# First layer of a two-layer transformer: expert rows fetched through a token table instead of scattered, and deeper rings of row and result buffers

**Profile.** One profiled execution on the slowest core, in us unless ns is written; L12 is line 12 of the kernel. 1 busy time (PEld: TensorE's weight loads), 2 busy tenths in 40 slices (PEclk: granted clock), 3 DMA queues, 4 the chain that ended last, 5 costly groups with the idle time before them and its releaser, 6 DMA issues.

```text
span 1484.7 us, 30180 instructions
## 1 busy us (share of the span) xinstructions
PE 1235.5 (83%) x9504; PEld 621.7 (42%) x9505; DVE 1041.0 (70%) x1867; ACT 863.9 (58%) x1427; POOL 377.3 (25%) x425
## 2 busy tenths in 40 slices
PE   6289999999999999999971499289997999899881
PEld 3022222222222222233260388145556433788860
DVE  7599999999999999999352144669996400344438
ACT  5068888888888888888860145422226444344443
POOL 5100000000000000000414444066650276244443
PEclk9579999999999999999995699589998999999996
DMA  5200000000000000014373122500000011122233
GB/s 177 101 23 23 23 19 14 15 23 23 23 23 23 23 18 13 17 29 163 94 127 69 47 60 56 190 1 0 1 0 1 16 49 54 41 59 58 57 92 114
DMA packets 54968, 72.68 MB, mean 49 GB/s; under 512 B 8556, under 2 KB 42604, under 8 KB 54360
## 3 DMA queue, kind: packets, MB, share of 16 engines
q1 hardware_dynamic: 45544, 50.12, 10.6%
q0 software_dynamic: 8464, 20.96, 5.6%
q10 hardware_dynamic: 864, 0.26, 0.1%
HBM read 41.66 MB, written 29.34 MB: 48 GB/s over the span
## 4 chain that ended last, share of the span: by engine, by line
PE 51%; ACT 15%; issue 11%; DVE 7%; DMA 6%; POOL 6%; SPq 1%; ACTq 1%; DVEq 1%; POOLq 0%
PE sums L798 14%; ACT xa L1127 11%; PE pair L768 7%; PE pair L821 7%; DMA routed_outputs<-arena,home 4%; PE pair L951 4%; PE pair L1006 4%; PE pair L1040 3%; PE pair L1032 3%; PE pair L962 3%; POOL arena L713 3%; POOL sorted_rows L681 2%; DVE arena L1311 2%; ACT o_rows L1081 1%; PE turn L782 1%
## 5 line engine op out<-in xcount | busy, mean ns | idle before, releaser
L1311 DVE TENSOR_REDUCE arena<-pair 128x2 f32<-128x1024 f32 x512 | 610.4, 1221 | 47.4 <-PE pair L768 34.3
L1127 ACT ACTIVATE xa<-pair 128x1024 f32<-128x1024 f32 x512 | 519.3, 1021 | 110.4 <-PE pair L821 101.9
L798 PE MATMUL sums<-xa,arena 128*32 128x256 f32 x4096 | 327.7, 392 | 11.8 <-ACT o_rows L1081 9.4
L768 PE MATMUL pair<-arena 48*128 48x512 bf16 x1024 | 203.3, 395 | 45.8 <-DMA arena<-split_parts 19.8
L1198 ACT ACTIVATE arena<-pair,arena 128x128 f32<-128x128 f32 x440 | 125.4, 368 | 186.1 <-PE pair L951 186.1
L821 PE MATMUL pair<-arena 50*128 50x512 bf16 x1024 | 200.5, 388 | 2.2 <-DVE arena L1311 1.7
L951 PE MATMUL pair<-arena 128*128 128x128 f32 x880 | 127.7, 290 | 25.2 <-DVE arena L1509 19.3
L689 POOL DMA_INDIRECT routed_outputs<-arena,home x110 | 105.0, 954 | 171.3 <-DVE arena L1513 168.0
L798 PEld LDWEIGHTS sums<-xa,arena 128*32 128x32 f32 x4096 | 80.9, 108 | 155.3 <-issue 145.5
L611 POOL CAST arena<-arena 128x16 bf16<-128x16 f32 x32 | 6.3, 197 | 510.0 <-DVE arena L1319 510.0
L821 PEld LDWEIGHTS pair<-arena 50*128 50x128 bf16 x1024 | 49.1, 92 | 197.9 <-issue 115.5
(11 more groups left out here) (210 smaller groups left out, 1317.2 us busy)
## 6 DMA issues: line engine op xcount, KB each, us to landing
arena<-sorted_rows SPq DMA_DIRECT2D x112, 64.5 KB
sorted_rows<-xb POOLq DMA_DIRECT2D x4, 1548.0 KB, 16.0
arena<-split_parts SPq DMA_DIRECT2D x64, 96.0 KB
arena<-routed_outputs SPq DMA_DIRECT2D x24, 256.0 KB, 2.9
w_s<-in_w SPq DMA_DIRECT2D x2, 2064.0 KB, 7.9
arena<-split_parts SPq DMA_DIRECT2D x64, 64.0 KB
w_s<-in_w SPq DMA_DIRECT2D x2, 2048.0 KB, 12.5
split_parts<-xa SPq DMA_DIRECT2D x8, 384.0 KB, 3.8
```

Of the source, the lines that this page charges most:

```text
L768: last = mm(pairs[pair][:, u, :], q_rows[r][at, t, m * P:(m + 1) * P], k_rows[r][at, t, half * BLOCK:(half + 1) * BLOCK], start=True, stop ...
L798: last = mm(sums_bank[VPAD * h:VPAD * (h + 1), cols], v_quad[r][:, kt, h, :], probs[:, (2 * a + t) % 4, u, cols], start=kt == 0 and part = ...
L1127: nc.scalar.activation(probs[:, (2 * a + t) % 4, :, :].rearrange("p u n -> p (u n)"), pairs[score_pair(first, 2 * a + t)][:, :, :].rearran ...
L1311: nc.vector.tensor_reduce(half_max[r][:, m, 2 * t:2 * t + 2, half:half + 1], pairs[pair][:, :, :], AX.X, ALU.max, negate=True)\
```

**Old kernel.**

- time, median of 3 runs: 1487.05 us (1484.96 to 1490.82)
- the profiled execution: its time, and the span of its trace: 1486.48 us, 1484.7 us
- busy in the span: TensorE, VectorE, ScalarE, GpSimd: 1235.5, 1041.0, 863.9, 377.3 us
- granted TensorE clock, mean of the span: 0.927
- GpSimd in layer 0: first scatter issued, first result store issued, last result store issued: 793.50, 846.11, 930.84 us
- GpSimd in layer 1: first result store issued, last result store issued: 1276.11, 1435.94 us
- stretch 1290 to 1360 us of layer 1: result stores issued: 31 (one per 2.26 us)
- VectorE, one routing step over 128x256 f32 (line L1469, at 791.51 us): 0.42 us
- TensorE, first transpose of layer 0's expert tiles: 837.30 us

**Computes.**

```python
x = _layernorm(x + attn0(x))            # 4 x 1024 x 128, 16 heads
# switch block of layer 0
t = x.reshape(-1, 128)
route_prob = softmax(t @ switch_w + switch_b)
routes = argmax(route_prob)
for e in range(8):
    h = gelu(t @ w1[e] + b1[e])          # 128 -> 512
    y = h @ w2[e] + b2[e]                # 512 -> 128
    out = where(routes == e, y, out)
x = _layernorm(x + out * max(route_prob))
x = _layernorm(x + linear_attn1(x))
# block of layer 1: the two best of 8 experts, weighted, and 2 shared experts
x = _layernorm(x + moe1(x) + shared1(x))
```

**Patch.** In layer 0 nothing is scattered. SyncE stores the normed rows to DRAM in token order, with a row of zeros ahead (`x1_d`). VectorE makes one-hot masks of each token's row within its expert tile (`in_row`) and of its expert tile times its token number (`token_in`), TensorE adds their products over the 32 token tiles (`list_tokens`), and the result is a table, 128 rows by 40 expert tiles, of token numbers. Each expert tile is fetched by GpSimd with an indirect transfer by a column of this table, up to four tiles ahead, and stored by another column; a fetch and a store take turns in GpSimd's queue. Layer 1 keeps its scatter and its loads by SyncE. In both layers there are four `xs` and four `ys` buffers in place of two, and in layer 1 eight buffers of destinations. The rest of the diff, left out here, removes the first layer's padding rows in DRAM and passes the new tensors.

```diff
 TILE_SET = 4
+HOMES = 2 * TILE_SET
+XS_RING = 4
+LISTED = RTILES[0] + 1
+ONE_HOTS = 4
 LOOK = TILE_SET + 2
 TABLE = tuple(n + LOOK for n in RTILES)
...
         max_store = [sb(f"max_store{r}", [P, BLOCK]) for r in range(RING)]
+        listing = [max_store[0][:, 0:P]] + [max_store[0][:, P + n * LISTED:P + (n + 1) * LISTED] for n in range(5)]
+        row_no, list_no, dump_no = listing[0:3]
+        fetch_at, put_at = (m.bitcast(I32) for m in listing[3:5])
+        token_no = listing[5][:, 0:TILES]
         max_rows = [m[:, :].bitcast(BF16)[0:2 * GROUP, :] for m in max_store]
         o_rows = [sb(f"o_rows{h}", [P, BLOCK]) for h in range(HALVES)]
...
         tile_ef, tile_ep, tile_eq = (part(TABLE[1])[0:1, :] for _ in range(3))
+        pos_tile = part(TILES).bitcast(I32)
+        pos_tilef, pos_row = part(TILES), part(TILES)
+        in_list, token_in = (part(TILES * LISTED).rearrange("p (t n) -> p t n", t=TILES) for _ in range(2))
+        in_row = v_all[:, :].rearrange("p (t n) -> p t n", t=TILES)
+        unused, dump_at = part(LISTED), part(LISTED)
...
-        xs, xsT, ys = ([part(n) for p in range(2)] for n in (ROW, D, D))
+        xs = [part(ROW) for p in range(XS_RING)]
+        xsT = [part(D) for p in range(2)]
+        ys = [part(D) for p in range(TILE_SET)]
...
+        xs_in = [landed(f"xs_in{l}_", ("pool", "sp")[l], 1, XS_RING) for l in range(2)]
...
-        y_stored = [landed(f"y_stored{l}_", "pool") for l in range(2)]
+        y_stored = [landed(f"y_stored{l}_", "pool", 1, TILE_SET) for l in range(2)]
...
-            def expert_rows(l):
-                sp.wait_ge(scattered[l].sem, scattered[l].done(SLOTS[l] - 1))
-
-                def load(j, p):
-                    sp.wait_ge(xs_out[l].sem, xs_out[l].reuse(j))
-                    sp.dma_start(xs[p], xs_d[l][bass.ds(j * P, P), :]).then_inc(xs_in[l][p].sem, 16)
-
-                load(0, 0)
-                load(1, 1)
-                with sp.Fori(0, RTILES[l] // 2) as m:
-                    for p in range(2):
-                        load(2 * m + 2 + p, p)
+            sp.wait_ge(const_step, CONSTS)
+            sp.dma_start(x1_d[0:1, :], zeros[0:1, :]).then_inc(x1_stored, 16)
+            for g in range(BLOCKS):
+                sp.wait_ge(normed[0].sem, normed[0].done(g))
+                sp.wait_ge(first_normed[0].sem, first_normed[0].done(g))
+                sp.dma_start(x1_d[1 + g * BLOCK:1 + (g + 1) * BLOCK, :].rearrange("(t p) d -> p t d", p=P),
+                             xa_rows[:, g * BT:(g + 1) * BT, 0:D]).then_inc(x1_stored, 16)
+
+            def sorted_rows():
+                sp.wait_ge(scattered.sem, scattered.done(SLOTS[1] - 1))
+
+                def load(j, r):
+                    sp.dma_start(xs[r], xs_d[bass.ds(j * P, P), :]).then_inc(xs_in[1][r].sem, 16)
+
+                for r in range(XS_RING):
+                    load(r, r)
+                with sp.Fori(1, (RTILES[1] + 1) // XS_RING) as m:
+                    for r in range(XS_RING):
+                        sp.wait_ge(xs_out[1].sem, xs_out[1].done(XS_RING * (m - 1) + r))
+                        load(XS_RING * m + r, r)
 
             def load_outputs(l):
 
-                for p in range(2):
-                    sp.wait_ge(y_stored[l][p].sem, y_stored[l][p].done((RTILES[l] - 1 - p) // 2))
+                for r in range(TILE_SET):
+                    sp.wait_ge(y_stored[l][r].sem, y_stored[l][r].done((RTILES[l] - 1 - r) // TILE_SET))
...
-                for s in range(SLOTS[l]):
+            for to, pattern, base, step in ((row_no, [[1, P]], 0, 0), (list_no, [[1, LISTED]], 0, 0),
+                                            (token_no, [[P, TILES]], 1, 1), (dump_no, [[P, LISTED]], DUMP + 1, 1)):
+                nc.gpsimd.iota(to, pattern, base=base, channel_multiplier=step, allow_small_or_imprecise_dtypes=True)\
+                    .then_inc(numbered, 1)
+
+
+            def scatter():
+
+                for s in range(SLOTS[1]):
                     if s:
-                        pool.wait_ge(scattered[l].sem, scattered[l].done(s - 1))
+                        pool.wait_ge(scattered.sem, scattered.done(s - 1))
                         set_homes(s)
                     pool.wait_ge(home_set, 1 + s)
                     pool.sem_inc(waited[1], 1)
                     for t in range(TILES):
-                        nc.gpsimd.indirect_dma_start(xs_d[l], bass.IndirectOffsetOnAxis(pos[s][:, t:t + 1].bitcast(U32), 0),
-                                                     xa_rows[:, t, :], None).then_inc(scattered[l].sem, 16)
-
-            def store_experts(l):
+                        nc.gpsimd.indirect_dma_start(xs_d, bass.IndirectOffsetOnAxis(pos[s][:, t:t + 1].bitcast(U32), 0),
+                                                     xa_rows[:, t, :], None).then_inc(scattered.sem, 16)
+
+            def fetch_experts():
+
+                def fetch(j):
+                    if j >= XS_RING:
+                        pool.wait_ge(xs_turned[0].sem, xs_turned[0].done(j - XS_RING))
+                    pool.sem_inc(waited[1], 1)
+                    nc.gpsimd.indirect_dma_start(xs[j % XS_RING][:, 0:D], None, x1_d,
+                                                 bass.IndirectOffsetOnAxis(fetch_at[:, j:j + 1].bitcast(U32), 0))\
+                        .then_inc(xs_in[0][j % XS_RING].sem, 16)
+
+                def put(j):
+                    pool.wait_ge(y_ready[0].sem, y_ready[0].done(j))
+                    pool.sem_inc(waited[1], 1)
+                    nc.gpsimd.indirect_dma_start(ys_d, bass.IndirectOffsetOnAxis(put_at[:, j:j + 1].bitcast(U32), 0),
+                                                 ys[j % TILE_SET], None).then_inc(y_stored[0][j % TILE_SET].sem, 16)
+
+                for j in range(XS_RING):
+                    fetch(j)
+                pool.wait_ge(fetch_step, 4)
+                for j in range(RTILES[0]):
+                    put(j)
+                    if j + XS_RING < LISTED:
+                        fetch(j + XS_RING)
+
+            def store_experts():
+                l = 1
 
                 def store(j, k):
                     pool.wait_ge(y_ready[l].sem, y_ready[l].done(j))
                     pool.sem_inc(waited[1], 1)
-                    nc.gpsimd.indirect_dma_start(ys_d, bass.IndirectOffsetOnAxis(home[k % TILE_SET][:, 0:1].bitcast(U32), 0),
-                                                 ys[k % 2], None).then_inc(y_stored[l][k % 2].sem, 16)
-
-                sets, left = divmod(RTILES[l] - 1, TILE_SET)
+                    nc.gpsimd.indirect_dma_start(ys_d, bass.IndirectOffsetOnAxis(home[k % HOMES][:, 0:1].bitcast(U32), 0),
+                                                 ys[k % TILE_SET], None).then_inc(y_stored[l][k % TILE_SET].sem, 16)
+
+                rounds, left = divmod(RTILES[l] - 1, HOMES)
                 store(0, 0)
-                with pool.Fori(0, sets) as m:
-                    for k in range(1, 1 + TILE_SET):
-                        store(TILE_SET * m + k, k)
+                with pool.Fori(0, rounds) as m:
+                    for k in range(1, 1 + HOMES):
+                        store(HOMES * m + k, k)
                 for k in range(1, 1 + left):
-                    store(TILE_SET * sets + k, k)
-
-            pool.wait_ge(pad_zeroed, 16 * pads)
-            pool.wait_ge(route_step[0], PLACE_STEP[0])
-            scatter(0)
-            store_experts(0)
+                    store(HOMES * rounds + k, k)
+
+            pool.wait_ge(x1_stored, 16 * (BLOCKS + 1))
+            pool.wait_ge(fetch_step, 1)
+            fetch_experts()
 
 
...
 
+            def list_tokens():
+
+                for t in range(TILES):
+                    if t == 0:
+                        pe.wait_ge(list_step, 2)
+                    if t % (TILES // ONE_HOTS) == 0:
+                        pe.wait_ge(row_step, 1 + t // (TILES // ONE_HOTS))
+                    last = mm(banks[2][:, 0:LISTED], in_row[:, t, :], token_in[:, t, :], start=t == 0, stop=t == TILES - 1)
+                last.then_inc(listed, 1)
+
             def experts(l):
                 pe.wait_ge(ffn_in[l], 48)
 
-                def turn(j, p, fill):
-                    pe.wait_ge(xs_in[l][p].sem, xs_in[l][p].done(fill))
+                def turn(j, n, fill):
+                    r, p = n % XS_RING, n % 2
+                    pe.wait_ge(xs_in[l][r].sem, xs_in[l][r].done(fill))
                     pe.wait_ge(xs_out[l].sem, xs_out[l].reuse(j))
-                    nc.tensor.transpose(banks[p][:, 0:P], xs[p][:, 0:D], ident[:, :]).then_inc(xs_turned[l].sem, 1)
+                    nc.tensor.transpose(banks[p][:, 0:P], xs[r][:, 0:D], ident[:, :]).then_inc(xs_turned[l].sem, 1)
 
                 def up(j, p):
                     pe.wait_ge(xs_out[l].sem, xs_out[l].done(j))
@@ -972,7 +1033,7 @@
                     for k in range(count):
                         j, p = TILE_SET * m + 1 + k, (1 + k) % 2
                         up(j, p)
```

(97 more changed lines are left out.)

**After the run.** The edit cost 0.99% of the run time.

The change makes the kernel 1% slower: 1501.97 us (1501.44 to 1504.11), against 1487.44 us for the kernel before on the same chip; the ratio is 1.0099, with a 95% interval of 1.0076 to 1.0121. The forecast was 1476 us. The profiled execution has a span of 1499.8 us, against 1484.7.

A forecast was written before the change was run, and what follows sets the result against it. The prediction took a two-tile ring of store and fetch to bound layer 0's loop: 40 us lost against 26 won and some 2 at the ends, about 12 lost; layer 1 wins 22. About 11 us faster: 1476 us, 1455 to 1491.

The forecast's parts named there:

- the ring: Layer 0's tile loop: store, fetch, landing, TensorE wake, transpose to next store take 6.6 to 6.9 us for two tiles.
- the gain in layer 1: Second layer with four result buffers: 71 tiles go from 2.26 to about 1.95 us each, 22 us won.
- the start: Layer 0's expert stage: first fetch at about 809 us, 26 us earlier than the first load of before.
- The loop's length: Layer 0's tile loop: 38 steps take 125 us in place of 85, about 3.3 us a tile, 40 us lost.
- The single turn: Layer 0's loop: store 1.27, landing 2.5 to 2.8, TensorE wake 0.25, transpose to next store 2.6; 6.6 to 6.9 us.
- the table's 32 small products: TensorE before layer 0's first fetch: 0.47 us each at the half clock, half of that at the full one.
- The mask operations: VectorE before layer 0's first fetch: six operations of 1024 to 1280 columns, 1.2 to 1.5 us each.
- 26, and 2 at the ends: Layer 0: 26 us won by the earlier first fetch, some 2 us more at the ends, against 40 lost.
- the faster outcome: Whole kernel: about 11 us faster, at 1476 us; chance of faster 0.62.
- a slower case: Fetches landing after 4 us or TensorE at 1.2 GHz: 4 us a tile, layer 0 loses 39, whole 1504; slower 0.16.
- The rival readings: Follow-ups' alternatives: GpSimd's issue rate, gathers or table building cost the time; deeper rings slow layer 0's loop. No chances given.
- The 1447 us: Whole kernel if only GpSimd's issues, at least 2.5 us per tile for store and fetch, bound layer 0's loop; no chance given.

**Why the prediction was wrong.**

**The main cause: the ring in layer 0's tile loop.** GpSimd stores the results and fetches the rows of layer 0's expert tiles in one queue. The result of tile i stands on TensorE behind the transpose of tile i+2, whose rows are fetched only behind the store of tile i-2. One turn of store, fetch, landing, transpose, product and next store took 6.6 us for two tiles, and the 38 steps 135.0 us in place of 84.7. With the fetch issued ahead of the store, and nothing else changed, they took 98.2 us and the kernel 1467.4 us instead of 1502.0. So the order of two issues, with four row buffers, costs 34.5 us, more than the whole loss of 15. The prediction had this mechanism and its sign: it forecast a slower loop and named the ring. What went wrong was a set of sizes, all to the same side: the loop, the gain in layer 1, and the start.

**The loop's length was mis-sized.** I put it at 125 us, 40 more than before; it came to 50 more. The single turn was right (6.6 to 6.9 forecast, 6.57 in the chain). I took the turn for the whole step and left out what TensorE and VectorE do between products: once in four tiles they load and unpack the expert numbers of the next tiles. With this taken out (one run) the loop took 123.8 us, 3.26 us a tile, which is the bare ring. The granted clock also fell, to 0.91 over the loop from 1.00, and was 0.96 without the loads. The two together are 11 us; their shares weren't told apart.

**The layer 1 gain was mis-sized.** I forecast 22 us from four result buffers, at 1.95 us a tile. It was 12.6, at 2.10. I read 1.9 us off tiles that wait for no buffer, but that pair of transposes lay inside a group of four. In the kernel before, the transposes at 863.40 and 865.30 us were followed by this one, 2.64 us later:

```profile
867.94 0.27 PE L944 MATMUL pair<-ident,arena 128*128 128x128 f32 x1
```

At each group's edge the changed kernel has 2.6 us between two tiles of layer 1, and 2.0 to 2.2 for the next. I laid such longer steps on the wait for a buffer. With the load and unpacking of the expert numbers taken out every tile took 1.89 us and the 70 steps 132.3: the gap is theirs. The four result buffers gave 12.6 us, and 14.9 us more were held by the expert numbers.

**The start was late.** I expected the first fetch at about 809 us; it was issued at 813.36. The 809 hold only if the clock rises during the table's 32 small products, but it stayed at the half level throughout (0.50 from 794 to 813 us), and they took 13.85 us, 0.43 each. The mask operations were forecast at 1.2 to 1.5 us and took 1.49 for 1280 columns and 1.15 for 1024. Up to the first result store the change gave 22 us, where I had counted 28 (26, and 2 at the ends).

**The sum.** Forecast: 12 lost in layer 0, 22 won in layer 1. Measured: 28 lost and 12.6 won, 15 in all. Of the 26 us between the forecast of 1476 and the result, the loop's length makes 10, the gain in layer 1 9 and the start 6. With these numbers, the faster outcome needed both the bare ring and an undisturbed layer 1. I had written down a slower case, fetches that land only after 4 us or a clock of 1.2 GHz, with 4 us a tile and 1504 us. Its total is near the result by luck: the fetches landed in 2.5 us, the clock was low only in part, the loop took 3.55 us a tile, and the 1504 kept the 22 us of layer 1 that didn't come.

**The rival readings fell.** GpSimd's issues, two per tile, were not the bound: busy for 54% of the loop, it waited for results, and only with the fetch issued ahead of the store did it run without a wait, at 2.57 us a tile. The 1447 us that I gave for a loop bound by these issues alone wasn't reached there either: the kernel took 1467.4, with the same late start and the same small gain in layer 1. The deeper rings do no harm: put alone into the kernel before they took it to 1472.7 us. So the change joined a gain of 14 us, the rings, to a fetch that costs 29 us in this order and gives 5 in the other.

**What to carry to other kernels.**

When a load and a store share one queue, follow the order of all the engines once around: which store must be issued before the load that the next result needs? Divide the time of that turn by the tiles that it spans; the number of buffers and the order in the queue both set how many these are. Here one exchange of two lines took the span from two tiles to three and was worth 34.5 us. And read the pace of a loop over a whole iteration, not from its best pair of tiles: what comes once in four tiles is as much of the pace as the rest.

**What the runs showed of the hardware that I had not expected.**

- The load of one packed number from a table into an engine's register, with the unpacking of six expert numbers and the addresses computed from them, costs about 0.7 us on TensorE's path: 2.61 us between two tiles' starts with it, 1.89 without. The three parts weren't told apart. The profile shows them as an idle gap put down to "issue" or to ScalarE, never as an instruction of its own.
- In 13.85 us of unbroken small matmuls (64 records of 40 columns) the granted clock stayed at 0.50; it rose only behind them, in the first products of the expert tiles (0.63 from 813 to 824 us). In the changed kernel's tile loop it was 0.91 in the mean, and 1.00 with the fetch issued ahead of the store. The Trainium skill, page "TensorE: Matmul & The Clock Gate", section "Part 1: The HAM clock gate", says that the array's clock is gated between half and full by how busy it has been. The two levels in the trace agree with it; the 13.85 us without a rise are busy in the trace and stayed at the lower one.
- A gather of 128 rows of 512 bytes from DRAM, by 128 indexes, costs GpSimd 0.97 us and lands 2.5 us after its issue (median), about as the scatter of a tile's results in the same loop does (0.99 and 2.3 us).
